# A gated recurrence on one core: the candidate as 1 - 2 sigmoid(-2m), computed with the update gate in one activation

### Which function is being tuned?

```
def step(h, x_t):
    fused = sigmoid(concatenate([x_t, h]) @ w_W + w_b)
    hidden_state, output_state = split(fused, 2)
    memory_state = x_t @ wx_W + wx_b + hidden_state * (h @ wh_W + wh_b)
    h_new = output_state * h + (1.0 - output_state) * tanh(memory_state)
    return (h_new, h_new)
_, hs = scan(step, h0, swapaxes(x, 0, 1))
return x + swapaxes(hs, 0, 1)
```

### What was edited?

tanh(m) is written as 1 - 2 sigmoid(-2m). For that the state weights of the candidate's part are scaled by two (the hidden sums' bias is added twice, and the copy of the candidate sums has a scale of 2), so that the scan gives 2m. The update sums and the memory now lie 255 words apart in a pair of PSUM banks, both with a stride of two, so that one activation with the same scale reads both, 32 elements, and writes both slots of the mixing row. The carry row becomes (-2 unit, unit - h, h). The update sums in every second word have room for two copies in place of four, the very last update product writes one, and the unread product has 256 columns in place of 384. Before the loop the state weights are scaled and split in two pieces each.

```diff
         bank_r = [pb(f"bank_r{i}") for i in range(2)]
-        bank_z = [pb(f"bank_z{i}") for i in range(2)]
+        banks_mz = [pb(f"banks_mz{i}", 2) for i in range(2)]
+        bank_z = [banks_mz[i][:, BANK:2 * BANK] for i in range(2)]
         bank_c = [pb(f"bank_c{i}") for i in range(2)]
-        bank_memory = pb("bank_memory")
-        memory = bank_memory[:, 0:MEMORY * G]
-        bank_mix = pb("bank_mix")
-        mix_row = bank_mix[:, 0:MIX * G]
+        MEMORIES = BANK // 2
+        mix_row = [banks_mz[i][:, 0:MIX * G] for i in range(2)]
...
+        def memory(par, sg):
+            at = MEMORIES + sg * MEMORY * G
+            return banks_mz[par][:, at:at + MEMORY * G]
+
+        def memory_and_update(par, sg):
+            at, apart = MEMORIES + sg * MEMORY * G + 1, BANK - MEMORIES - 1
+            return banks_mz[par][:, at:at + 2 * apart].rearrange("p (k c) -> p k c", k=2)[:, :, 0:2 * G - 1:2]
+
+        def mix_slots(par):
+            return mix_row[par].rearrange("p (g s) -> p s g", s=MIX)[:, 1:, :]
...
-            for kc in range(KC):
-                nc.scalar.activation(ws[:, 0, kc, :], ws32[:, kc, :], ACT.Copy, scale=weight_unit
-                                     ).then_inc(high_weights, 1)
...
+            def turn_state(q):
+                return nc.scalar.activation(turned_state(q), state(q), ACT.Identity, scale=-1.0, bias=state_unit)
+
+            for i, (columns, ratio) in enumerate(RATIOS):
+                act.wait_ge(scales_ready, i + 1)
+                for kc in range(KC):
+                    nc.scalar.activation(ws[:, 0, kc, columns], ws32[:, kc, columns], ACT.Copy, scale=ratio
+                                         ).then_inc(high_weights, 1)
...
                     act.wait_ge(update_summed, n * BLOCK + (s + 1))
-                    nc.scalar.activation(mix_row[:, 2::MIX], gate_sums(bank_z[par], sg), ACT.Sigmoid,
-                                         scale=to_minus_one)
-
                     act.wait_ge(memory_ready, n * BLOCK + (s + 1))
-                    nc.scalar.activation(mix_row[:, 1::MIX], memory[:, 1::MEMORY], ACT.Tanh, scale=to_one
+                    nc.scalar.activation(mix_slots(par), memory_and_update(par, sg), ACT.Sigmoid, scale=to_minus_one
                                          ).then_inc(candidate_ready, 1)
...
                     act.wait_ge(carry_ready, n * BLOCK + (s + 2))
-                    nc.scalar.activation(minus_state(new), state(new), ACT.Copy, scale=-1.0)
+                    turn_state(new)
...
             def stay_busy(par):
-                unread = bank_z[par][:, GROUP * G:]
+                unread = bank_z[par][:, 1::2]
...
-                         o == 0 and bias_of != CANDIDATE)
-                        for bias_of in biases for o in range(KC)]
+                         o == 0 and again == 0 and bias_of != CANDIDATE)
+                        for bias_of in biases for again in range(2 if bias_of == HIDDEN else 1) for o in range(KC)]
...
-                                if (gate, half) != (R, low):
-
-                                    to, moving = four_sums(gate, par, sg, o), four_times(moving)
+                                if (gate, half) == (R, low) or (gate, half, o, kc) == (Z, low, KC - 1, KC - 1):
+                                    to = to[:, 0, :]
+                                else:
+                                    moving = repeated(moving, to.shape[1])
```

More of the change, by code:

```diff
@@ L48, in sb, with pb @@
             return ctx.enter_context(nc.sbuf_tensor(name, shape, dt))
-        def pb(name):
-            return ctx.enter_context(nc.psum_tensor(name, [P, 512], fp32))
+        BANK = 512
+        def pb(name, banks=1):
+            return ctx.enter_context(nc.psum_tensor(name, [P, banks * BANK], fp32))
         def sem(name):
@@ L93, in gated_recurrence @@
         weight_unit, state_unit, input_unit = (unit[:, i:i + 1] for i in range(3))
+        twice_weight_unit = sb("twice_weight_unit", [P, 1], fp32)
+        minus_twice_state_unit = sb("minus_twice_state_unit", [P, 1], fp32)
+        RATIOS = ((slice(0, C * KC * P), weight_unit), (slice(C * KC * P, GATES * KC * P), twice_weight_unit[:, 0:1]))
         weight_shrink, state_shrink, input_shrink = (shrink[:, i:i + 1] for i in range(3))
@@ L97, in gated_recurrence @@
         bank_r = [pb(f"bank_r{i}") for i in range(2)]
-        bank_z = [pb(f"bank_z{i}") for i in range(2)]
+        banks_mz = [pb(f"banks_mz{i}", 2) for i in range(2)]
+        bank_z = [banks_mz[i][:, BANK:2 * BANK] for i in range(2)]
         bank_c = [pb(f"bank_c{i}") for i in range(2)]
-        bank_memory = pb("bank_memory")
-        memory = bank_memory[:, 0:MEMORY * G]
-        bank_mix = pb("bank_mix")
-        mix_row = bank_mix[:, 0:MIX * G]
-        state_bounds, input_bound = bank_memory[:, 0:2], bank_mix[:, MIX * G:MIX * G + 1]
+        MEMORIES = BANK // 2
+        mix_row = [banks_mz[i][:, 0:MIX * G] for i in range(2)]
+        state_bounds, input_bound = (banks_mz[i][:, MIX * G:MIX * G + n] for i, n in enumerate((2, 1)))
         state_weights_in = [sem(f"state_weights_in{k}") for k in range(KC)]
@@ L144, in gated_recurrence, with turned_state @@
         block = ctx.enter_context(nc.Block())
+        def memory(par, sg):
[6 more added lines that the diff above has]
+            return mix_row[par].rearrange("p (g s) -> p s g", s=MIX)[:, 1:, :]
         def state(q):
             return carry[:, q, MIX - 1::MIX]
-        def minus_state(q):
+        def turned_state(q):
             return carry[:, q, 1::MIX]
@@ L241, in _ @@
             last = KC - 1
[L242 to L246, removed]
+            for i, (columns, ratio) in enumerate(RATIOS):
+                pool.wait_ge(scales_ready, i + 1)
+                nc.gpsimd.tensor_tensor(ws_scaled[:, columns], ws32[:, last, columns],
+                                        ratio.broadcast_to([P, columns.stop - columns.start]), ALU.mult
+                                        ).then_inc(low_last_weights, 1)
+            pool.wait_ge(low_last_weights, 2)
+            pool.wait_ge(high_weights, KC * len(RATIOS))
             nc.gpsimd.tensor_tensor(ws[:, 1, last, :], ws_scaled[:, :], ws[:, 0, last, :], ALU.subtract
@@ L263, in copy_candidate @@
             def copy_candidate(par):
-                nc.scalar.activation(bank_c[par][:, 1:HIDDENS:MEMORY], bank_c[par][:, HIDDENS:HIDDENS + GROUP * G], ACT.Copy
-                                     ).then_inc(candidate_copied, 1)
-            act.wait_ge(scales_ready, 1)
-            for kc in range(KC):
-                nc.scalar.activation(ws[:, 0, kc, :], ws32[:, kc, :], ACT.Copy, scale=weight_unit
-                                     ).then_inc(high_weights, 1)
-            act.wait_ge(scales_ready, 2)
-            nc.scalar.activation(minus_state(0), state(0), ACT.Copy, scale=-1.0).then_inc(carry_ready, 1)
+                nc.scalar.activation(bank_c[par][:, 1:HIDDENS:MEMORY], bank_c[par][:, HIDDENS:HIDDENS + GROUP * G], ACT.Copy,
+                                     scale=2.0).then_inc(candidate_copied, 1)
+            def turn_state(q):
+                return nc.scalar.activation(turned_state(q), state(q), ACT.Identity, scale=-1.0, bias=state_unit)
+            for i, (columns, ratio) in enumerate(RATIOS):
+                act.wait_ge(scales_ready, i + 1)
+                for kc in range(KC):
+                    nc.scalar.activation(ws[:, 0, kc, columns], ws32[:, kc, columns], ACT.Copy, scale=ratio
+                                         ).then_inc(high_weights, 1)
+            turn_state(0).then_inc(carry_ready, 1)
             nc.scalar.activation(high(0), state(0), ACT.Copy).then_inc(high_ready, 1)
@@ L287, in _ @@
             act.reg_load(to_minus_one, back[0:1, 1:2].bitcast(int32))
-            act.wait_ge(rows_filled, 3)
+            act.wait_ge(rows_filled, 4)
             act.wait_ge(candidate_summed, 1)
@@ L321, in _ @@
                     act.wait_ge(carry_ready, n * BLOCK + (s + 2))
-                    nc.scalar.activation(minus_state(new), state(new), ACT.Copy, scale=-1.0)
+                    turn_state(new)
         @block.vector
         def _(dve):
-            nc.vector.memset(mix_row, 0.0).then_inc(rows_filled, 1)
-            nc.vector.memset(bank_z[1][:, GROUP * G:], 0.0).then_inc(rows_filled, 1)
+            for row in mix_row:
+                nc.vector.memset(row, 0.0).then_inc(rows_filled, 1)
+            nc.vector.memset(bank_z[1], 0.0).then_inc(rows_filled, 1)
             nc.vector.memset(reset_row[:, 0::MEMORY], 0.0).then_inc(rows_filled, 1)
@@ L357, in _ @@
             nc.vector.tensor_tensor(units[:, :], weight_unit, state_unit, ALU.mult).then_inc(unit_steps, 1)
-            dve.wait_ge(unit_steps, 6)
+            nc.vector.tensor_scalar(twice_weight_unit[:, :], weight_unit, 2.0, None, ALU.mult).then_inc(unit_steps, 1)
+            nc.vector.tensor_scalar(minus_twice_state_unit[:, :], state_unit, -2.0, None, ALU.mult).then_inc(unit_steps, 1)
```

(57 more changed lines are left out.)

### What did one profiled run look like?

One profiled execution on the slowest core, in us unless ns is written; L12 is line 12 of the kernel. 1 busy time (PEld: TensorE's weight loads), 2 busy tenths in 40 slices (PEclk: granted clock), 3 DMA queues, 4 the chain that ended last, 5 costly groups with the idle time before them and its releaser, 6 DMA issues.

```text
span 889.3 us, 54975 instructions
## 1 busy us (share of the span) xinstructions
PE 772.4 (87%) x23368; PEld 643.4 (72%) x23368; DVE 541.7 (61%) x2716; ACT 374.5 (42%) x2188; POOL 10.0 (1%) x25
## 2 busy tenths in 40 slices
PE   4888888888888888888888888888888888888887
PEld 3777777777777777777777777777777777777776
DVE  6566666666665666656666666666566666666665
ACT  4444444444444444444444444444444444444443
POOL 4000000000000000000000000000000000000000
PEclk9999999999999999999999999999999999999999
DMA  2000000000000000000000000000000000000000
GB/s 93 4 12 12 12 12 12 0 12 12 12 12 0 12 12 12 12 11 1 12 12 12 12 0 12 12 12 12 9 3 12 12 12 12 0 12 12 12 6 6
DMA packets 10231, 10.27 MB, mean 12 GB/s; under 512 B 1264, under 2 KB 9712, under 8 KB 10224
## 3 DMA queue, kind: packets, MB, share of 16 engines
q1 hardware_dynamic: 9936, 10.10, 3.5%
q10 hardware_dynamic: 288, 0.07, 0.0%
HBM read 5.97 MB, written 4.19 MB: 11 GB/s over the span
## 4 chain that ended last, share of the span: by engine, by line
PE 63%; DVE 16%; ACT 14%; issue 6%; DMA 0%; ACTq 0%; DVEq 0%
PE bank_r L541 27%; PE bank_z L541 18%; PE bank_c L548 17%; DVE highs L401 15%; ACT bank_mix L306 10%; ACT bank_mix L302 4%; DVE tops L331 0%; DMA h_sb<-h 0%; PE bank_c L482 0%; PE bank_z L482 0%; PE bank_r L482 0%; ACT wi L281 0%; DVE powers L338 0%; ACT xsplit L260 0%; DVE shrink L341 0%
## 5 line engine op out<-in xcount | busy, mean ns | idle before, releaser
L541 PEld LDWEIGHTS bank_r<-highs,ws 128*128 128x128 f16 x4096 | 136.2, 96 | 230.8 <-DVE highs L401 230.7
L541 PE MATMUL bank_r<-highs,ws 128*128 128x32 f16 x4096 | 188.8, 181 | 102.2 <-DVE highs L401 102.2
L548 PE MATMUL bank_c<-highs,ws 128*128 128x8 f16 x4096 | 230.7, 169 | 0.0
L396 DVE TENSOR_TENSOR_SCAN bank_memory<-reset_row,bank_c 128x32 f32<-128x32 f32 x512 | 117.0, 229 | 173.0 <-ACT reset_row L298 173.0
L401 DVE TENSOR_TENSOR_SCAN highs<-bank_mix,carry 128x48 f16<-128x48 f32 x512 | 131.1, 256 | 149.5 <-ACT bank_mix L306 149.5
L322 ACT ACTIVATE carry<-carry 128x16 f32<-128x16 f32 x512 | 115.5, 226 | 208.3 <-DVE carry L403 204.9
L541 PE MATMUL bank_z<-highs,ws 128*128 128x32 f16 x4096 | 181.3, 180 | 0.0
L548 PEld LDWEIGHTS bank_c<-highs,ws 128*128 128x128 f16 x4096 | 174.6, 96 | 0.0
L445 PE MATMUL bank_z<-ws 128*128 128x384 f16 x512 | 166.6, 325 | 0.0
L298 ACT ACTIVATE reset_row<-bank_r 128x16 f32<-128x16 f32 x512 | 94.8, 185 | 154.4 <-PE bank_r L541 154.4
L302 ACT ACTIVATE bank_mix<-bank_z 128x16 f32<-128x16 f32 x512 | 86.0, 168 | 140.8 <-PE bank_z L541 140.8
(11 more groups left out here) (71 smaller groups left out, 608.0 us busy)
## 6 DMA issues: line engine op xcount, KB each, us to landing
X<-x SPq DMA_DIRECT2D x33, 128.0 KB, 2.0
y<-X SPq DMA_DIRECT2D x32, 128.0 KB, 1.7
ws<-w_state SPq DMA_DIRECT2D x2, 384.0 KB, 3.7
wi<-w_input SPq DMA_DIRECT2D x2, 384.0 KB, 5.1
bias<-bias ACTq DMA_DIRECT2D x1, 64.0 KB, 4.2
h_sb<-h ACTq DMA_DIRECT2D x1, 8.0 KB, 3.5
```

The source lines that it names most:

```text
L396: nc.vector.tensor_tensor_scan(memory, reset_row[:, :], memory_sums(par, sg), 0.0, ALU.mult, ALU.add).then_inc(memory_ready, 1)
L541: last = nc.tensor.matmul(to, weights(ws, part, kc, gate, o), moving, start=False, stop=True, skip_group_check=True)
L548: last = nc.tensor.matmul(hidden_sums(par, sg, o), weights(ws, part, kc, C, o), half_columns(half, q, kc), start=False, stop=True, skip_gr ...
```

### How fast was the old version?

| what | value |
|---|---|
| median time | 892.05 us |
| the profiled execution: its own time, its span | 891.83 us, 889.3 us |
| PE, PEld busy | 772.4 us (87%), 643.4 us (72%) |
| DVE, ACT busy | 541.7 us (61%), 374.5 us (42%) |
| granted TensorE clock, mean of the core | 0.999 |
| chain that ended last, by engine | PE 63%, DVE 16%, ACT 14%, issue 6% |
| update sigmoid (L302), 128x16 x512 | 168 ns each |
| tanh (L306), 128x16 x512 | 165 ns each |
| unread product (L445), 128x384 x512 | 325 ns each |

### Faster or slower?

Change in run time: +1.5%.

The changed kernel takes 905.37 us (median of 4 runs, 905.20 to 905.51) against 892.09 us, a ratio of 1.0149 (95% interval 1.0131 to 1.0167): slower by 13.3 us. It was forecast faster, at 874 us.

A forecast was written before the change was run, and what follows sets the result against it. The prediction took the latency of a step, 512 times over, as the bound. It summed 892 - 18 for the loop + 0.7 for setup to about 874.5 us and predicted 874 us, 80% between 862 and 886.

The forecast's parts named there:

- The second activation comes off the path: Loop step, after the update sigmoid: the tanh, 0.08 us behind it, no longer waits its turn; 0.05 of that gained.
- The memory scan hands over in about 0.04 us: Memory scan to merged activation: scan ends 401.58, activation starts 401.62, the last wait by 0.03 us; 0.05 of 0.08 gained.
- 16 more elements in the activation cost 0.015 us: Merged activation on ScalarE: reads 32 elements in place of 16, at about 1 ns each, some 0.015 us more.
- The weight split in two pieces costs 0.7 us once: Setup before the loop: the two-piece weight split adds about 0.7 us once, by estimate.
- Fewer columns for TensorE gain nothing: TensorE's update products: fewer columns end them a little earlier, gaining nothing once the memory is the last wait.
- the unread product ends long before the next step: TensorE, end of step: it ends at 401.97, long before the next high half; 128 columns fewer gain nothing.
- A lower TensorE clock as the way to a slower kernel: TensorE in the loop: lower clock for a tenth adds some 50 us, about 925 us; slower by any way 0.10.
- The rest of the sum: Whole kernel: 0.035 us a step gained, 18 us in 512 steps, and 0.7 us added once, about 874.5 us.

### Why was the prediction wrong?

The main cause: the merged activation has two waits, and the later of them, for the memory scan, became an instruction of its own on ScalarE's queue, with the activation issued behind it. The scan's hand-over took 0.10 us a step, so the merging gained nothing, and what it added, a longer activation and 1.4 us of setup, made the kernel 13.3 us slower. With one counted semaphore raised by both producers, and nothing else changed, the hand-over took 0.03 us and the kernel 871.26 us in place of 905.37.

Point by point:

- **The second activation comes off the path.** Right. The tanh started 0.08 us behind the update sigmoid in the kernel before, and nothing but ScalarE itself held it, as the memory scan had ended 0.09 us before: with a single wait the merged activation started 0.03 us after the memory scan, 1.44 us into the step, where the tanh had started at 1.50.
- **The memory scan hands over in about 0.04 us, an estimate from hand-overs of 0.03 us, so that 0.05 of the 0.08 us are gained.** This is the step that failed: the hand-over measured 0.10 us, and the activation started 1.51 us into the step, no earlier than the tanh had. The estimate was taken from instructions with one wait, and the diff put two before the activation. The trace shows the difference by name: a semaphore instruction of 17 ns on ScalarE's queue, starting 0.02 to 0.03 us after the scan's end, and the activation 0.07 to 0.08 us after that start. The 0.06 us lost against the estimate are 31 us over 512 steps, which is about the whole distance from the forecast of 874 us to 905.37. The Trainium skill, in "Perfetto Trace Analysis", section "Identifying Dependency Chains", says that an instruction waiting on several engines may have EventSemaphore instructions with the additional conditions put ahead of it. The trace agrees: there is such an instruction ahead of this activation in each step, and none ahead of the two activations of the kernel before, which have one wait each.
- **Which wait is taken out.** The forecast did not think of it, and it matters. In all three kernels with two waits it was the one written last. With the two waits written in the other order the semaphore instruction ran behind the update products instead, and the kernel took 893.16 us. That still doesn't bring the gain, as the update products end only 0.03 us or so ahead of the memory scan, and then their side pays 0.10 us.
- **16 more elements in the activation cost 0.015 us.** Right: 182 ns against 165, 0.017 us. Together with a start at 1.51 us in place of 1.50 that is the 0.025 us by which a step got longer.
- **The weight split in two pieces costs 0.7 us once.** The loop started 1.4 us later. What stands out there is not the split but VectorE's first fill of the carry row, 1.07 us in place of 0.24; why it takes longer no run shows.
- **Fewer columns for TensorE gain nothing, and the unread product ends long before the next step.** Right for the time, but the forecast put nothing for the writes to every second word. They made the input products of the update gate 243 ns in place of 192 and the unread product 389 in place of 325. These still ended in time, even at a step of 1.66 us. With two separate sigmoids, and the strided writes kept, the kernel took 890.07 us against 891.82 for the kernel before.
- **A lower TensorE clock as the way to a slower kernel.** It didn't happen: the granted clock was 1.00, and TensorE was busy for more of the time, not less. The kernel got slower by another way, which the forecast didn't have.

The rest of the sum holds, though not in each term. The kernel with one wait in place of two measured 871.26 us where the sum had 874: its loop gained 1.70 - 1.66 = 0.04 us a step, some 21 us by the spans, where the sum had 0.035 and 18, and its first state scan came 1.7 us later (19.35 us), where the sum had 0.7. Two small misses went opposite ways.

What the profile suggested and the runs refuted is the strided writes. TensorE's busy share rose from 87% to 92%, and parts of the chain ran through TensorE without a gap. What decided was the distance from each step's state scan to its first product: 0.31 us before and 0.32 after. With one counted wait, at a step of 1.66 us, it was 0.31 again. Busy time that overlaps a wait for something else is no cause.

### What carries over to other kernels?

When two instructions are merged, their waits are merged too. In a loop bound by hand-overs count the semaphores that each instruction on the path waits for; where there are two, let both producers raise one semaphore and wait for the sum, which was worth 34 us here. Such a count is safe only where neither producer can run a step ahead of the other; here both need the state that this very activation leads to. Before a busier engine is blamed, measure the same milestones from the step's start in both traces: here the first product (0.31 us into the step), the reset gate's sigmoid (0.96) and the memory scan (1.18) agreed to 0.01 us, so what was lost, and the gain that was missing, lay behind it.

### What did the runs show of the hardware?

- With two waits ahead of an activation the one written last stood as an instruction of 17 ns on ScalarE's queue, in each of 512 steps of three kernels. Where its semaphore came last or nearly so, the activation started 0.10 us after the producer in place of 0.03. A second wait that had long been met, put ahead of such a late one, cost 0.067 us a step (891.82 to 926.27 us over 512 steps).
- Two activations of 16 elements with nothing between them started 0.08 us apart though each lasts 0.165 us; merging them was worth at most that.
- TensorE writing every second word of PSUM: nine products of 64 columns took 0.66 us in place of 0.42 us for nine that write words side by side, by estimate 52 ns each in place of 29 ((0.66 - 0.24) / 8 and (0.42 - 0.19) / 8, the first term the record of nine, the second that of one). Nine into `bank_c`, side by side, from the kernel with two activations:

```profile
401.52 0.42 PE L515 MATMUL bank_c<-xsplit,wi 128*128 128x64 bf16 x9
```

- ScalarE's 128x16 activation that adds a per-partition bias (Identity) took 319 ns where the Copy with a constant scale took 226. It lay off the path: the kernel with two activations has the longer one and wasn't slower than the kernel before.
